# State-space steps dt by ScalarE's Softplus function in a two-layer decoder kernel

### What is the reference?

```python
xz = x @ W_in + b_in
x_proj, z = jnp.split(xz, 2, axis=-1)
u = _silu(x_proj)
A = -jnp.exp(A_log)
x_dbl = u @ W_x + b_x
Bm, Cm = jnp.split(x_dbl, 2, axis=-1)
dt = jax.nn.softplus(u @ W_dt + b_dt)
...
def step(h, inp):
    u_t, dt_t, B_t, C_t = inp
    dA = jnp.exp(dt_t[..., None] * A)
    h = h * dA + (dt_t * u_t)[..., None] * B_t[:, None, :]
    y_t = jnp.einsum('bds,bs->bd', h, C_t) + D_param * u_t
    return (h, y_t)
...
y = y * _silu(z)
return y @ W_out + b_out
```

### Which lines change?

Each block of dt becomes one ScalarE activation, Softplus with the bias added, that reads PSUM and writes dt. The exp, log, relu and correction operations on ScalarE, VectorE and GpSimd go, with the buffer dt_l. Ahead of the loop the product for B (narrow, now into bank 1) comes before the product for dt, and no longer waits for the whole gating of the feed-forward block. The product for dt block 1 moves from ahead of the loop to steps 8 and 9. Blocks 2 and 3 get their Softplus together at step 24; the gates' products z take other banks, and the two of the second half of the batch move from steps 22 and 23 to 24 and 25.

```diff
--- before.py
+++ after.py
@@ -275,7 +275,6 @@
         seen = A(NBUF * HW).rearrange("p (n t) -> p n t", n=NBUF)
         c_wide = A(NBUF * HW).rearrange("p (n t) -> p n t", n=NBUF)
         dt_e = A(NH * BT).rearrange("p (n t) -> p n t", n=NH)
-        dt_l = A(3 * HW).rearrange("p (n t) -> p n t", n=3)
         yg = dt_e
         s3_ang = arena[:, hist_at:hist_at + NF * BT].rearrange("p (n t) -> p n t", n=NF)
         s3_t = c_wide.rearrange("p n t -> p (n t)").rearrange("p (n t) -> p n t", n=2)
@@ -716,18 +715,10 @@
                    ALU.subtract).then_inc(S("bc_parts"), 1)
 
             h0 = cols(0)
-            ve.wait_ge(S("dt_exp"), 1)
-            then(ts(dtu[:, 0, h0], bank(4), 1.0, None, ALU.add))
-            stt(dtu[:, 0, h0], dtu[:, 0, h0], 1.0, bank(4), ALU.subtract, ALU.subtract).then_inc(S("dt_lost"), 1)
-            ve.wait_ge(S("dt_lost"), 1)
-            ve.wait_ge(S("dt_relu"), 1)
-            then(tt(dt[:, 0, h0], bank(0), dtu[:, 0, h0], ALU.subtract))
             b_left(0).then_inc(S("bc_left"), 1)
             ve.wait_ge(S("bc_left"), 1)
             then(nc.vector.tensor_copy(bc_parts[32:64, h0], bc_r[32:64, h0]))
             b_low(0)
-            ve.wait_ge(S("dt_log"), 1)
-            tt(dt[:, 0, h0], bank(5), dt[:, 0, h0], ALU.add).then_inc(S("dt"), 1)
             ve.wait_ge(S("dt"), 1)
             then(tt(dtu[:, 0, h0], dt[:, 0, h0], u4[:, 0, h0], ALU.mult))
 
@@ -1043,39 +1034,13 @@
                 ts(diag_d[:, n], ident, W("d_skip")[:, n:n + 1], None, ALU.mult).then_inc(S("diag_d"), 1)
             residual_half(4, 0, row_in[:, ROWS.index("b_out")])
 
-            def kept_of(m):
-                return dtu[:, m % 2, cols(m // 2)]
-
-            def exp_of(m):
-                return dt_e[:, m % 2, cols(m // 2)]
-
-            def dt_of(m):
-                return dt[:, m % 2, cols(m // 2)]
-
-            def softplus(m, part):
-
-                if part == 0:
-                    po.wait_ge(S("dt_exp"), m + 1)
-                    step(ts(kept_of(m), exp_of(m), 1.0, 1.0, ALU.mult, ALU.add))
-                if part == 1:
-                    join()
-                    step(ts(kept_of(m), kept_of(m), 1.0, -1.0, ALU.mult, ALU.add))
-                if part == 2:
-                    join()
-                    step(tt(kept_of(m), exp_of(m), kept_of(m), ALU.subtract))
-                if part == 3:
-                    join()
-                    po.wait_ge(S("dt_relu"), m + 1)
-                    step(tt(dt_of(m), dt_of(m), kept_of(m), ALU.add))
-                if part == 4:
-                    join()
-                    po.wait_ge(S("dt_log"), m + 1)
-                    tt(dt_of(m), dt_of(m), dt_l[:, m - 1], ALU.add).then_inc(S("dt"), 1)
-                if part == 5:
-                    po.wait_ge(S("dt"), m + 1)
-                    tt(kept_of(m), dt_of(m), u4[:, m % 2, cols(m // 2)], ALU.mult).then_inc(S("dtu_ready"), 1)
-
-            SOFTPLUS = {1: (1, 4, 5, 6, 10, 11), 2: (17, 18, 19, 20, 26, 28), 3: (24, 30, 32, 34, 36, 41)}
+            def step_input(m):
+
+                h = cols(m // 2)
+                po.wait_ge(S("dt"), m + 1)
+                tt(dtu[:, m % 2, h], dt[:, m % 2, h], u4[:, m % 2, h], ALU.mult).then_inc(S("dtu_ready"), 1)
+
+            STEP_INPUTS = {11: 1, 27: 2, 35: 3}
 
             def latent_scale(g):
 
@@ -1099,9 +1064,8 @@
                 if q >= NBUF:
                     po.wait_ge(S("seen_used"), q - NBUF + 1)
                 tt(seen[:, q % NBUF], hist[:, q % NBUF], c_wide[:, q % NBUF], ALU.mult).then_inc(S("read_out"), 1)
-                for m in SOFTPLUS:
-                    if q in SOFTPLUS[m]:
-                        softplus(m, SOFTPLUS[m].index(q))
+                if q in STEP_INPUTS:
+                    step_input(STEP_INPUTS[q])
                 if q == 0:
                     power(3, 1)
                     h = slice(HB, B)
@@ -1358,24 +1322,10 @@
                 act(bc_f[0:32, cols(g)], bank(k)[0:32], ACT.Identity, bias=W("b_x")[0:32]).then_inc(S("xdbl"), 1)
                 act(bc_parts[0:32, cols(g)], bank(k)[0:32], ACT.Identity, bias=W("b_x")[0:32]).then_inc(S("bc_high"), 1)
 
-            def step_abs(m, k, dst):
+            def softplus(m, k):
+
                 ac.wait_ge(S("dt_mm"), m + 1)
-                act(dst, bank(k), ACT.Abs, bias=W("b_dt")[:, m % 2:m % 2 + 1]).then_inc(S("dt_abs"), 1)
-
-            def step_relu(m, k, dst):
-                ac.wait_ge(S("dt_mm"), m + 1)
-                act(dst, bank(k), ACT.Relu, bias=W("b_dt")[:, m % 2:m % 2 + 1]).then_inc(S("dt_relu"), 1)
-
-            def step_exp(m, dst):
-                ac.wait_ge(S("dt_abs"), m + 1)
-                act(dst, dst, ACT.Exp, scale=-1.0).then_inc(S("dt_exp"), 1)
-
-            def step_log(m, dst, src):
-                ac.wait_ge(S("dt_exp"), m + 1)
-                act(dst, src, ACT.Ln, bias=1.0).then_inc(S("dt_log"), 1)
-
-            def block_of(tile, m):
-                return tile[:, m % 2, cols(m // 2)]
+                act(dt[:, m % 2, cols(m // 2)], bank(k), ACT.Softplus, bias=W("b_dt")[:, m % 2:m % 2 + 1]).then_inc(S("dt"), 1)
 
             def fading(q):
 
@@ -1390,14 +1340,9 @@
 
             for n in range(NH):
                 inner(n, 0, 4 + n)
-            table_of(ACT.Exp)
-            step_abs(0, 0, bank(4))
-            step_exp(0, bank(4))
-            step_relu(0, 0, bank(0))
-            rows_b(0, 2)
-            table_of(ACT.Ln)
-            ac.wait_ge(S("dt_lost"), 1)
-            step_log(0, bank(5), bank(4))
+            table_of(ACT.Softplus)
+            rows_b(0, 1)
+            softplus(0, 0)
             table_of(ACT.Exp)
             ac.wait_ge(S("fade_zero"), 1)
             ac.wait_ge(S("neg_a"), 2)
@@ -1454,11 +1399,6 @@
 
             faded = 3
             for q in range(NQ):
-                if q == 0:
-                    step_abs(1, 6, block_of(dt_e, 1))
-                    step_relu(1, 6, block_of(dt, 1))
-                if q == 1:
-                    step_exp(1, block_of(dt_e, 1))
                 if q == 3:
                     for k in range(2):
                         ac.wait_ge(S("fold_vo_mm"), 4 * (k + 1))
@@ -1471,33 +1411,26 @@
                 if q == 5:
                     columns_out(3, 1)
                 if q == 8:
-                    step_log(1, dt_l[:, 0], block_of(dt_e, 1))
                     inner(0, 1, 4)
                     inner(1, 1, 5)
+                    table_of(ACT.Softplus)
+                    softplus(1, 6)
                     table_of(ACT.Exp)
-                if q == 15:
-                    step_abs(2, 6, block_of(dt_e, 2))
-                    step_relu(2, 6, block_of(dt, 2))
-                if q == 16:
-                    step_exp(2, block_of(dt_e, 2))
                 if q == 17:
                     rows_b(1, 7)
                 if q == 19:
                     ac.wait_ge(S("bc_left"), 2)
                     act(bc_parts[32:64, cols(1)], bc_r[32:64, cols(1)], ACT.Copy).then_inc(S("bc_mid"), 1)
-                if q == 20:
-                    step_abs(3, 4, block_of(dt_e, 3))
-                    step_relu(3, 4, block_of(dt, 3))
-                if q == 21:
-                    step_exp(3, block_of(dt_e, 3))
                 if q % NS == 2 and q > NS:
                     y_out(q // NS - 1)
                 if q == 24:
-                    step_log(2, dt_l[:, 1], block_of(dt_e, 2))
-                    step_log(3, dt_l[:, 2], block_of(dt_e, 3))
-                    gate_in(0, 0, 6)
-                    gate_in(1, 0, 7)
-                    gate_in(0, 1, 0)
+                    table_of(ACT.Softplus)
+                    softplus(2, 6)
+                    softplus(3, 4)
+                    table_of(ACT.Silu)
+                    gate_in(0, 0, 7)
+                    gate_in(1, 0, 0)
+                    gate_in(0, 1, 6)
                     gate_in(1, 1, 4)
                     table_of(ACT.Exp)
                 if q in (29, 30):
@@ -1823,15 +1756,14 @@
             def steps(m, k, n):
                 return mm(bank(k), wdt[:, n, m % 2 * P:(m % 2 + 1) * P], u4[:, n, cols(m // 2)], start=(n == 0), stop=(n == NH - 1))
 
-            pe.wait_ge(S("gated"), 6)
             for n in range(NH):
                 pe.wait_ge(S("u_in"), n + 1)
+                ins = narrow(0, 1, n)
+            ins.then_inc(S("xdbl_mm"), 1)
+            for n in range(NH):
                 ins = steps(0, 0, n)
             ins.then_inc(S("dt_mm"), 1)
             pe.wait_ge(S("gated"), 2 * NF)
-            for n in range(NH):
-                ins = narrow(0, 2, n)
-            ins.then_inc(S("xdbl_mm"), 1)
             residual_in(3, 1, 7)
             project3(1, 7)
 
@@ -1980,9 +1912,6 @@
             pe.wait_ge(S("xdbl"), 1)
             widen_b(0)
             widen_b(1)
-            for n in range(NH):
-                ins = steps(1, 6, n)
-            ins.then_inc(S("dt_mm"), 1)
             stay_awake(4, 3)
             pe.wait_ge(S("diag_d"), NH)
```

(21 more changed lines are left out.)

### What does the profiler show before the change?

The page is one execution under the profiler, slowest core; times in us unless marked ns, Lnnn a source line. Parts: engine busy times, 40 slices in busy tenths (PEclk is TensorE's granted clock), DMA queues, the critical chain, the costliest instruction groups (busy, mean ns, idle before and its releaser), DMA issues. The chain is left out here.

```text
span 365.6 us, 5686 instructions
## 1 busy us (share of the span) xinstructions
PE 314.8 (86%) x1758; PEld 239.0 (65%) x1758; DVE 301.9 (83%) x746; ACT 222.6 (61%) x515; POOL 201.8 (55%) x240
## 2 busy tenths in 40 slices
PE   5949396898998999868869989898799989999993
PEld 2647295686765647734436965576698668989873
DVE  0798999997988899999999999999949434754945
ACT  4666233334265869897777638888565656765742
POOL 2399996765504051899999999969503700100111
PEclk9978599899999999999996999999999999999997
DMA  8910000000000003345544534534100000000011
GB/s 257 417 63 2 1 0 3 0 1 2 0 2 1 0 2 119 121 138 161 148 130 114 186 104 146 160 126 139 64 2 0 2 1 0 3 0 2 1 30 29
DMA packets 11525, 24.45 MB, mean 67 GB/s; under 512 B 1231, under 2 KB 2255, under 8 KB 11239
## 3 DMA queue, kind: packets, MB, share of 16 engines
q1 hardware_dynamic: 11495, 24.09, 20.2%
HBM read 23.50 MB, written 0.59 MB: 66 GB/s over the span
## 5 line engine op out<-in xcount | busy, mean ns | idle before, releaser
L1101 POOL TENSOR_TENSOR arena<-arena 128x512 f32<-128x512 f32 x63 | 80.0, 1280 | 22.7 <-DVE arena L746 21.2
L746 DVE TENSOR_TENSOR_SCAN arena<-arena,ps 128x512 f32<-128x512 f32 x64 | 77.2, 1208 | 0.1
L1387 ACT ACTIVATE arena<-arena,neg_a 128x508 f32<-128x508 f32 x64 | 44.0, 717 | 6.9 <-DVE arena L746 5.9
L1863 PE MATMUL ps<-first_in,arena 128*128 128x128 f32 x256 | 41.0, 284 | 3.9 <-POOL arena L1101 3.7
L739 DVE TENSOR_TENSOR ps<-arena,ps 128x512 f32<-128x512 f32 x64 | 43.1, 676 | 0.1
L1147 POOL TENSOR_TENSOR rstd<-veps,mhalf 128x4 f32<-128x4 f32 (+2 forms) x6 | 5.0, 838 | 67.5 <-DVE veps L848 35.5
L1863 PEld LDWEIGHTS ps<-first_in,arena 128*128 128x128 f32 x256 | 32.3, 146 | 14.9 <-POOL arena L1101 8.3
L774 DVE TENSOR_REDUCE arena<-ps 128x2 f32<-128x496 f32 x32 | 21.3, 667 | 24.8 <-PE ps L1909 24.8
L1847 PE MATMUL ps<-arena,pick_wide 96*128 96x512 bf16 x64 | 25.2, 399 | 11.8 <-DVE arena L746 11.4
L1676 PE MATMUL ps<-arena,first_in 128*128 128x128 f32 (+1 forms) x192 | 26.2, 299 | 9.4 <-POOL arena L971 9.4
L1250 ACT ACTIVATE arena<-arena 128x64 f32<-128x64 f32 x31 | 12.9, 415 | 33.4 <-DVE arena L581 33.4
(11 more groups left out here) (302 smaller groups left out, 808.8 us busy)
## 6 DMA issues: line engine op xcount, KB each, us to landing
arena<-c_rows_dram SPq DMA_DIRECT2D x64, 256.0 KB, 3.2
fold_in<-in_fold_dram SPq DMA_DIRECT2D x1, 2056.0 KB, 11.2
late_in<-in_late_dram SPq DMA_DIRECT2D x1, 1423.5 KB, 17.2
early_in<-in_early_dram SPq DMA_DIRECT2D x1, 921.5 KB, 13.0
xres<-in_x_dram SPq DMA_DIRECT2D x1, 512.0 KB, 13.8
kv_ctx<-in_context_dram SPq DMA_DIRECT2D x1, 480.0 KB, 7.0
first_in<-in_first_dram SPq DMA_DIRECT2D x1, 465.0 KB, 3.4
rows_in<-in_rows_dram SPq DMA_DIRECT2D x1, 384.0 KB, 14.3
```

Source lines behind the costliest of these rows:

```text
L746: nc.vector.tensor_tensor_scan(hist[:, q % NBUF], fade[:, q % NFADE], chain(q), 0.0, ALU.mult, ALU.add).then_inc(S("scan"), 1)
L1101: tt(seen[:, q % NBUF], hist[:, q % NBUF], c_wide[:, q % NBUF], ALU.mult).then_inc(S("read_out"), 1)
L1387: act(fade[:, q % NFADE].rearrange("p (b t) -> p b t", t=T)[:, :, 1:], dt[:, n, cols(g)].rearrange("p (b t) -> p b t", t=T)[:, :, 1:], ACT ...
L1863: ins = mm(y_bank(p // NS)[:, b * T:(b + 1) * T], seen[:, p % NBUF, b * T:(b + 1) * T], ident, is_transpose=True, start=False, stop=last a ...
```

### What were the times without the change?

| | |
|---|---|
| time, median of 3 runs | 368.13 us (367.89 to 369.22) |
| span of the profiled execution, first to last instruction | 365.6 us |
| PE busy | 314.8 us (86%) |
| PEld (weight loads) busy | 239.0 us (65%) |
| VectorE (DVE) busy | 301.9 us (83%) |
| ScalarE (ACT) busy | 222.6 us (61%) |
| GpSimd (POOL) busy | 201.8 us (55%) |
| the 64 scans on VectorE | 77.2 us, 1208 ns each |
| mean granted TensorE clock | 0.957 of full speed |

### What happened to the run time?

Change in run time: -0.36%.

The changed kernel took 366.63 us (median; 365.06 to 367.21), the kernel before, timed beside it, 368.14 us (366.78 to 369.22). The ratio is 0.9964, with a 95% interval of 0.9947 to 0.9981: 1.5 us less, inside the stated range and on the side that was forecast, but the sum behind it had only 0.4 us.

What follows compares the result with a forecast made beforehand. VectorE was taken to set the loop's pace, TensorE to hold the loop's start and pace the tail. The sum was 368.13 - 0.2 (ahead of the loop) - 0.2 (less crowding) = 367.7 us, range 366.0 to 369.0 us.

Steps and rivals of the forecast that it cites:

- The loop goes at VectorE's pace, and work of ScalarE and GpSimd lies off that path: In the loop: VectorE busy 10.00 of 10.00 us, 1.71 us per step; some twenty ScalarE and GpSimd operations lost off path.
- Less crowding between GpSimd and VectorE would give 0.2 us: In the loop, no place named: less crowding between the two engines may give back another 0.2 us.
- Ahead of the loop only 0.2 us would be gained: Before the first drive: TensorE holds the start, so VectorE being ready some 2 us earlier gains only about 0.2 us.
- The gates at step 24 would end later, but in time: Step 24: gates end near 193.1 us instead of 192.58; next fade ready near 195.3, wanted near 196.4; slack about 1 us.
- The tail would not change: After the loop: the tail, paced by TensorE, is untouched.
- The feared low-clock stretch: Step 24 into tail: low clock stretches TensorE's products, fade comes late; about 370.5 us; slower by over 0.5%: 0.12.

### Why was the prediction right, and which of its terms was too small?

**What the change is worth, and the main cause.** The change saves 1.5 us (368.14 to 366.63 us, ratio 0.9964, interval 0.9947 to 0.9981). In the traces 0.34 us of it come ahead of the loop and 1.30 us in it. The main cause is work dropped from GpSimd in the loop. GpSimd does not set the loop's pace, but its work got in the way of VectorE, which does: at three places it stretched a VectorE operation (0.73, 0.24 and 0.06 us), at two it made TensorE late and VectorE wait for it (0.14 and 0.07 us). With 15 operations on scratch data put back on GpSimd and its products dt*u for blocks 2 and 3 back at their old steps, while TensorE and ScalarE kept the changed order, the loop went from 117.03 to 118.47 us (118.33 before) and the time to 367.81 us (ratio 0.9981, interval 0.9966 to 0.9997).

**The loop goes at VectorE's pace, and work of ScalarE and GpSimd lies off that path: right.** With few exceptions scans follow each other at 1.71 us in both kernels where nothing else stands between them. The exceptions before the change are the gain: two of them, behind scans 15 and 35, reach VectorE through TensorE, a way that the prediction did not have.

**Less crowding between GpSimd and VectorE would give 0.2 us: the right mechanism, mis-sized; the loop gave 1.30 us, 1.03 of it in this way.** This is the term of the sum that failed. It was a guess: the prediction names no place in the loop for it. The largest piece, 0.73 us, was a tiny VectorE operation of a layer norm behind scan 37 (4 values per partition; 0.17 us alone, as at 277.68 us in the kernel before, with GpSimd idle), which took 0.89 us because it came while a GpSimd product of 1.27 us ran. In the traces of both kernels and of the four variants of them it ends 0.02 to 0.05 us after that product: 214.72 against 214.70 before, 212.41 against 212.36 after (there it starts 0.12 us before the product ends, and takes its 0.17). Moving one GpSimd addition from step 36 to step 38 in the kernel before took those 0.73 us out of the loop, and adding one GpSimd addition to the changed kernel at step 36 lengthened its loop by 0.89 us.

The Trainium skill says, in SBUF — State Buffer, Who interferes with whom, that VectorE and GpSimd share a pair of ports as an exclusive lock, held for the whole instruction, and that a tensor_scalar in a 2-port mode or an operation with two SBUF inputs takes part. The trace agrees: the small tensor_scalar ends with the product and is not slowed in proportion. No trace names the mode that it ran in. The scans, with one input in SBUF and one in PSUM, are not held up: they took 1.19 to 1.22 us beside GpSimd's products.

**Ahead of the loop only 0.2 us would be gained, though four VectorE operations, three of ScalarE and a table load go: right that TensorE holds the start, near in size (0.34 us), but by another way.** After the change VectorE is ready 2.71 us before it can multiply the first row of B (the first drive), since TensorE's feed-forward product of 3.73 us is in front of that row in both kernels. The 0.2 us were to come from the time between the spread row and the first drive. That shrank by only 0.07 us (0.55 us before, 141.39 to 141.94; 0.48 us after, 140.45 to 140.93). The other 0.27 us came from TensorE itself, whose work the prediction took as only reordered: counted from VectorE's gating operation at the start of this stretch, its first product starts 0.10 us earlier and the feed-forward product 0.27 us earlier. Why its stream became shorter by the other 0.17 us is not shown, and that the two sizes lie close is luck. With this part of the change alone the stretch went from 11.49 to 11.15 us and the kernel took 367.58 us (ratio 0.9987, interval 0.9972 to 1.0002).

**The gates at step 24 would end later, but in time: right.** They were estimated 0.5 us later. They end at 191.43 us (192.58 before), and against the scans, which come 1.45 us earlier here, that is 0.3 us later. The first exp(dt*A) behind them is done near 193.6 us (192.85 + 0.72), and scan 29 wants it at 194.94 us: 1.4 us to spare, where 1.1 us were estimated.

**The tail would not change: right.** It is 104.12 us before and 104.13 after. The feared low-clock stretch did not cost anything there: in both traces the granted clock in the tail is low (0.50) only in the last 4 us, in which TensorE is idle.

**What stays open.** Moving one addition brought 1.1 us in the median (ratio 0.9959, interval 0.9944 to 0.9974), by the ratio no less than the whole change, but its trace shows 0.73. The 0.14 us behind scan 35 return when GpSimd's work returns, but which of its operations makes TensorE late there was not isolated.

### What carries over to other kernels?

When the bounding engine shows no idle time, look for operations of it that took longer than the same form elsewhere, above all tiny ones: 0.89 us for 4 values is a wait that is counted as work. Here that wait belonged to work on an engine "off the path", and moving one operation there by two steps took the same 0.73 us out as deleting it. And before counting a removed chain as a gain, look for what else ends at the same moment: here a chain of four VectorE operations, three of ScalarE and a table load was worth at most 0.34 us, because TensorE arrived just as late.

### What did the runs show of the hardware?

**An ordinary operation on a side engine can cost the bounding engine most of its length.** The 1.27 us addition added to the changed kernel cost its loop 0.89 us. The direction also turns: where VectorE's operation with two SBUF inputs came first, GpSimd's took 1.77 us instead of 1.27, in the kernel after at step 18:

```profile
175.54 0.68 DVE L711 TENSOR_TENSOR arena<-arena 32x512 f32<-32x512 f32 x1
175.59 1.77 POOL L1066 TENSOR_TENSOR arena<-arena 128x512 f32<-128x512 f32 x1 [0.44 <-PE ps L1795]
```

**A low TensorE clock cost time in one place of the loop and none in another.** Two profiled executions, of the kernel before with only the first block of dt by Softplus and of the kernel before with one GpSimd addition moved from step 36 to 38, had a stretch at 0.50 of full speed (1.2 GHz) that fell on the dt products of steps 12 and 13. Stretches of the second (busy us of PE, PEld, DVE, ACT, POOL; granted clock; DMA share; GB/s), and its timeline:

```profile
160.00:164.00 4.00, 2.78 (x14) 1.80 (x14) 4.00 (x5) 3.97 (x7) 4.00 (x4) 0.81 0.63 147
164.00:168.00 4.00, 3.75 (x11) 1.93 (x10) 3.82 (x5) 2.56 (x5) 4.00 (x5) 0.50 0.50 166
```

```profile
165.72 1.91 PE L1824 MATMUL ps<-arena,late_in 128*128 128x512 f32 x2
...
167.42 0.63 PE L1847 MATMUL ps<-arena,pick_wide 96*128 96x512 bf16 x1
...
168.09 0.70 DVE L739 TENSOR_TENSOR ps<-arena,ps 128x512 f32<-128x512 f32 x1 [0.27 <-PE ps L1847]
```

The dt product took 1.91 us (1.02 at full clock), the row of B 0.63 (0.39), and VectorE waited for it: 0.27 us here and 0.39 at the next step. In the kernel before a stretch at 0.50 lay between about 191 and 198 us, with little extra TensorE work, and no scan was late. Ahead of the fall in the stretches above, from 158 to 162 us, TensorE had been busy 2.12 us of 4 at a granted clock of 1.00.

**The new order seems to spare some of these stretches.** The three profiled executions with the change's order on TensorE and ScalarE had none in the loop, the three with the old order all had one or two. Over all timed executions, a mean clock of 0.970 or more came in 14 of 29 with the new order (3 of 7 of the changed kernel, 5 of 12 with 15 operations put back on GpSimd and 6 of 10 with one GpSimd addition added) and in none of 49 with the old. In the changed kernel with the 15 operations put back, the five executions at 0.973 or more had spans of 364.4 to 365.7 us, the seven at 0.968 or less 365.8 to 366.8. It doesn't explain the gain: the kernel with the 15 operations put back came to that clock about as often as the changed one and still took 367.81 us, and at clocks of 0.958 to 0.963 the changed kernel's spans were 364.5 to 365.1 us, those of the kernel before 365.3 to 367.1. What keeps the clock up was not tried.
